# Attention rebuilt head by head, its output projection copied by ScalarE and added by transfers from GpSimd

## The chip, the core and the metric

The kernel runs on one core of a Trainium2 chip. The metric is the device time of one execution in microseconds. TensorE multiplies matrices out of SBUF into PSUM, VectorE and ScalarE work element by element (ScalarE has the exponential and the logarithm), GpSimd and SyncE (SP) mostly issue DMA transfers. Each engine works through its own queue in order, and semaphores tie the queues together.

## What is computed

A graph network of 1250 nodes with 512 features and 20000 edges, in two layers: a graph convolution with batch norm, a mixture of 16 experts (4 for each node), an attention over the edges, and a second mixture. The attention is the part that changes:

```python
qkv = x @ W_qkv.T + b_qkv                       # 8 heads of 64
scores = einsum('ehd,ehd->eh', Q[receivers], K[senders]) / sqrt(64)
ex = exp(scores - segment_max(scores)[receivers])
att = ex / segment_sum(ex)[receivers]
msg = segment_sum(att[:, :, None] * V[senders])
x = x + msg.reshape(n, 512) @ W_ff.T + b_ff     # x goes in layer-normed
```

An edge can occur several times, so the kernel works densely on all 1250 x 1250 pairs with a matrix of counts.

## The kernel before

The nodes lie in NT = 10 tiles of TP = 125 rows; `k.X` holds the running features, one row per partition, `k.XT` the normalised ones turned (4 blocks of 128 features). The stages `adjacency_stage`, `graph_stage`, `mixture_stage`, `attention_stage` and `feedforward_stage` run one after the other with a barrier behind each block. The adjacency stage leaves the counts `k.A16` (16-bit); the graph stage makes of them an additive mask `k.M` (L430: 0 where there is an edge, -1e30 where there is none) beside the aggregation L502.

The attention (from L917) loops four times over a pair of heads (`Fori(0, PAIRS)`). Each turn has three phases.

Projection: TensorE makes Q and K of both heads (L1101, float32, 24 instructions each) into the six banks `score` and `turn`, then V (L1112). ScalarE adds the bias and rounds to float32r (`Q`, `KHIGH`; L1063, L1069), VectorE keeps the remainders (L993, L999), so that a score product is two fast float32r products, K's high and low part against Q stacked over its remainder.

Units: 20 steps, one for each head and tile of receivers, written out as a pipeline over the queues. In step s TensorE does the scores of unit s (L1129, six products), the turning of unit s-2 (L1141, ten transposes into `turn`) and the product with V of unit s-3 (L1153, float32, 20 instructions of 96 columns). VectorE adds the mask and takes the row maximum (L1018), makes the exponent's shift of it (L1022), multiplies the exponential of unit s-1 by the counts and sums it (L1029), and divides the message of unit s-4 by that sum (L1048). ScalarE does the exponential of unit s (L1077) and copies the turned probabilities of unit s-2 out of PSUM (L1085). There is one score buffer: the scores of a unit wait for the mask of the unit before.

Output: the messages are turned (L1159), copied (L1089), multiplied with the pair's 128 rows of W_ff (L1168, float32), and VectorE adds the ten products to `k.X` (L1053). GpSimd only adds the bias of the projection to `k.X` (L983). SP loads the weights of the next pair behind the projection (L973 and `load_qkv`, L911) and W_ff and the biases behind the output products (`load_rest`, L964), so ScalarE's first instruction of a turn waits for W_ff's landing.

Of the kernel before, what the change touches and what calls it, by code (L numbers as in the profile page):

```python
# [26 lines left out]
NEG = -1.0e30  # L27
# [23 lines left out]
def adjacency_stage(nc, k, d):  # L51
# [9 lines left out]
    with ctx:  # L61
# [24 lines left out]
        nodes_i = k.M[:, 4:6, :].rearrange("p t c -> p (t c)").bitcast(I32)  # L86
        counts = [k.M[:, 2 * p:2 * p + 2, :].rearrange("p t c -> p (t c)").bitcast(F32) for p in range(2)]
# [26 lines left out]
        with nc.Block() as block:  # L114
# [187 lines left out]
            def _(act):  # L302
# [4 lines left out]
                def copy_counts(b, p):  # L307
                    act.wait_ge(block_mm, b + 1)
                    nc.scalar.activation(five(counts[p]), blocks5(pA[p][0:TP, 0:1280]), ACT.Copy).then_inc(counts_copied, 1)
                    nc.scalar.activation(k.A16[:, bass.ds(b, 1), :].rearrange("p o (a b) -> p (o a) b", b=250),  # L310
                                         blocks5(pA[p][0:TP, 0:1280]), ACT.Copy).then_inc(block_taken, 1)
# [95 lines left out]
def graph_stage(nc, k, d):  # L407
# [4 lines left out]
    with ctx:  # L412
# [6 lines left out]
        logit_mm, masked_out, agg_mm, agg_taken = sem("logit_mm"), sem("masked_out"), sem("agg_mm"), sem("agg_taken")  # L419
# [5 lines left out]
        with nc.Block() as block:  # L425
            @block.vector
            def _(dve):

                for t in range(NT):
                    nc.vector.tensor_scalar(k.M[:, t, :], k.A16[:, t, :], 0.0, NEG, ALU.is_equal, ALU.mult).then_inc(masked_out, 1)  # L430
# [234 lines left out]
def mixture_stage(nc, k, d):  # L665
# [13 lines left out]
    with ctx:  # L679
# [30 lines left out]
        with nc.Block() as block:  # L710
            @block.sync
            def _(sp):
                load_qkv(sp, k, d, 0)
# [197 lines left out]
def load_qkv(sp, k, d, i):  # L911

    for j in range(3):
        sp.dma_start(k.WQKV[:, j, :, :], d["qkv_w"].rearrange("(c p) f -> p c f", p=128)[:, :, bass.ds(128 * i + D * j, 128)]).then_inc(k.wqkv_in, 16)


def attention_stage(nc, k, d):  # L917
# [4 lines left out]
    sem = lambda n: nc.alloc_semaphore(name=n)  # L922
    PAIRS = HEADS // 2
    UNITS = 2 * NT
    SCALE = 1.0 / float(np.sqrt(DK))
    WIDE = 96
    with ctx:
        WFF = sb("WFF", [128, D], F32)
        BQK = sb("BQK", [128, 2], F32)
        BV = sb("BV", [TP, 128], F32)  # L930
        BFF = sb("BFF", [TP, D], F32)


        Q = [sb(f"Q{h}", [128, N], F32R) for h in range(2)]
        KHIGH = [sb(f"KHIGH{h}", [128, N], F32R) for h in range(2)]
        KLOW = [sb(f"KLOW{h}", [128, N], F32R) for h in range(2)]
        own = [slice(0, DK), slice(DK, 2 * DK)]
        other = [slice(DK, 2 * DK), slice(0, DK)]
        V = sb("V", [TP, NT, 128], F32)
        MASKED = [sb(f"MASKED{p}", [TP, N], F32) for p in range(2)]  # L940
        PROB = [sb(f"PROB{p}", [TP, N], F32) for p in range(3)]
        PROBT = [sb(f"PROBT{p}", [TP, NT, TP], F32) for p in range(2)]
        MSG = sb("MSG", [TP, NT, 2, DK], F32)
        MSGT = sb("MSGT", [128, N], F32)
        TOP = sb("TOP", [TP, UNITS], F32)
        SHIFT = sb("SHIFT", [TP, UNITS], F32)
        DEN = sb("DEN", [TP, 2, NT], F32)
        score = pb("score", [128, 1536], F32)
        turn = pb("turn", [128, 3, 512], F32)
        out_bank = [pb(f"out_bank{p}", [128, 512], F32) for p in range(2)]  # L950
        wff_in, bff_in, bff_added = sem("wff_in"), sem("bff_in"), sem("bff_added")
        proj_mm, v_done = sem("proj_mm"), sem("v_done")
        q_high, q_low, k_high, k_low = sem("q_high"), sem("q_low"), sem("k_high"), sem("k_low")
        scores_seen = sem("scores_seen")
        score_mm, masked, shift_done, exp_done, weighted = sem("score_mm"), sem("masked"), sem("shift_done"), sem("exp_done"), sem("weighted")
        prob_turned, prob_copied, msg_mm, msg_copied = sem("prob_turned"), sem("prob_copied"), sem("msg_mm"), sem("msg_copied")
        den_floored, den_inverted, msg_turned, msgt_copied = sem("den_floored"), sem("den_inverted"), sem("msg_turned"), sem("msgt_copied")
        ff_mm, ff_added = sem("ff_mm"), sem("ff_added")
        bank = lambda i: score[:, 512 * i:512 * (i + 1)] if i < 3 else turn[:, i - 3, :]

        with nc.Block() as block:
            @block.sync
            def _(sp):
                def load_rest(i):  # L964
                    sp.dma_start(BQK[:, :], d["qk_b"][bass.ds(i, 1)].rearrange("o (p j) -> p (o j)", p=128)).then_inc(wff_in, 16)
                    sp.dma_start(BV[:, :], d["v_b"][bass.ds(i, 1)].to_broadcast([TP, 128])).then_inc(wff_in, 16)
                    sp.dma_start(WFF[:, :], d["ff_w"][bass.ds(128 * i, 128), :]).then_inc(wff_in, 16)

                load_rest(0)
                sp.dma_start(BFF[:, :], d["ff_b"].rearrange("(a n) -> a n", a=1).to_broadcast([TP, D])).then_inc(bff_in, 16)  # L970
                with sp.Fori(1, PAIRS) as i:

# [815 lines left out]
```

## Time and profile before

| | |
|---|---|
| median of 3 runs | 1938.79 us (1938.78 to 1940.72) |
| span of the profiled execution | 1937.6 us, 24070 instructions |
| its own time | its span and about 1.2 us around it, if it is as long as the median |
| TensorE (PE) busy | 1591.8 us, 82% |
| VectorE (DVE) busy | 862.5 us, 45% |
| ScalarE (ACT) busy | 504.1 us, 26% |
| GpSimd (POOL) busy | 258.3 us, 13% |
| mean granted TensorE clock | 0.912 of full speed |

Busy shares are averages over five stages with different limits. What a change in one stage is worth has to be read in that stage's window: which engine is never idle there, and which wait ends last. In the profile PE stands for TensorE's products and PEld for its loads of weights, which overlap them; a form such as 125x500 is partitions by columns. The granted clock has two levels, 1.00 (2.4 GHz) and 0.50 (1.2 GHz); a window between the two mixes them.

### The profile page before, as it was taken

Reading aid. Unit: us, or ns where it says so; the run is one execution under the profiler, and the core shown is the slowest. Engines: PE = TensorE matmul, PEld = TensorE weight load, DVE = VectorE, ACT = ScalarE, POOL = GpSimd, SP = SyncE. Lnnn points to the kernel's source line nnn. Section 1 sums busy time; section 2 is a strip of 40 time slices with the busy share of each in tenths; the row PEclk is TensorE's granted clock in tenths of the full one; section 3 lists DMA queues with packets and bytes.
Section 4 is the critical chain, followed back from the end, with each engine's and each line's share of the span. In section 5 each row is a group of like instructions: output and inputs, shape, how many; then the busy total and the mean of one; then the engine's idle time right before and its main releaser. Section 6 shows DMA issues by size and latency. Waiting matters only on the chain. (4 is left out here: it accounts for less than half of the span.)

```text
span 1937.6 us, 24070 instructions
## 1 busy us (share of the span) xinstructions
PE 1591.8 (82%) x7774; PEld 1137.0 (59%) x7775; DVE 862.5 (45%) x1845; ACT 504.1 (26%) x815; POOL 258.3 (13%) x258
## 2 busy tenths in 40 slices
PE   2988899640999961799899998996999999999990
PEld 1565454520666640498597796794544687368870
DVE  3977402640111116576575574675721222034463
ACT  0123000200222211354353453552311111013240
POOL 0000200364011128300000000001221100000005
PEclk9999899555999985799999999998899999999995
DMA  3000000064455646100000000003332211036565
GB/s 95 0 0 0 1 0 0 2 175 128 155 197 200 209 138 161 43 17 1 25 1 9 17 2 9 1 1 104 131 94 76 76 33 44 0 130 215 164 227 170
DMA packets 88753, 147.91 MB, mean 76 GB/s; under 512 B 27639, under 2 KB 42475, under 8 KB 88666
## 3 DMA queue, kind: packets, MB, share of 16 engines
q0 software_dynamic: 41264, 73.75, 12.8%
q1 hardware_dynamic: 36521, 52.02, 8.5%
q10 hardware_dynamic: 10880, 20.97, 2.8%
q8 instruction: 55, 0.90, 0.2%
q14 instruction: 33, 0.26, 0.0%
HBM read 101.00 MB, written 45.58 MB: 76 GB/s over the span
## 5 line engine op out<-in xcount | busy, mean ns | idle before, releaser
L1153 PE MATMUL out_bank<-V,PROBT 125*125 125x96 f32 x1600 | 185.3, 271 | 0.0
L1153 PEld LDWEIGHTS out_bank<-V,PROBT 125*125 125x125 f32 x1600 | 180.7, 189 | 0.0
L1018 DVE CUSTOM_DVE_ANT_0 MASKED<-score,M 125x1250 f32<-125x1250 f32 x80 | 116.8, 1460 | 79.7 <-PE score L1129 79.6
L1077 ACT ACTIVATE PROB<-MASKED,SHIFT 125x1250 f32<-125x1250 f32 x80 | 107.2, 1340 | 171.5 <-DVE SHIFT L1022 169.5
L816 DVE COPY OUT<-mbank 128x512 f32<-128x512 f32 x54 | 37.3, 692 | 251.5 <-PE mbank L905 251.5
L1610 PE MATMUL fbank<-LATE,XT 128*125 128x512 f32 x320 | 144.0, 612 | 3.6 <-ACT XT L1523 2.0
L1029 DVE CUSTOM_DVE_ANT_0 PROB<-PROB,A 125x1250 f32<-125x1250 f32 x80 | 116.1, 1452 | 0.0
L270 PE MATMUL pA<-hot_src,hot_dst 125*125 125x500 bf16 (+1 forms) x576 | 110.5, 350 | 0.9 <-DVE hot_src L225 0.9
L1610 PEld LDWEIGHTS fbank<-LATE,XT 128*125 128x125 f32 x320 | 61.6, 194 | 82.4 <-issue 80.0
L905 PE MATMUL mbank<-W,HID 128*128 128x512 f32 x216 | 99.0, 601 | 13.3 <-ACT HID L855 13.3
L1141 PE MATMUL turn<-IDENT,PROB 125*125 125x125 f32 x800 | 101.9, 274 | 7.7 <-ACT PROBT L1085 5.6
L1085 ACT ACTIVATE PROBT<-turn 125x500 f32<-125x500 f32 (+1 forms) x240 | 105.3, 510 | 8.2 <-PE turn L1141 7.9
L225 DVE TENSOR_SCALAR hot_src<-nodes,src_e 125x1250 bf16<-125x1250 f16 x192 | 104.1, 542 | 0.0
L897 PE MATMUL mbank<-SLOTST,W 128*128 128x256 f32 x432 | 101.0, 388 | 1.2 <-ACT SLOTST L842 1.2
L1141 PEld LDWEIGHTS turn<-IDENT,PROB 125*125 125x125 f32 x800 | 94.4, 188 | 10.0 <-ACT PROBT L1085 7.1
L897 PEld LDWEIGHTS mbank<-SLOTST,W 128*128 128x128 f32 x432 | 83.9, 195 | 25.3 <-issue 13.1
L1129 PE MATMUL score<-KHIGH,Q 128*125 128x500 f32 (+1 forms) x240 | 91.1, 379 | 8.8 <-DVE KLOW L999 8.7
L270 PEld LDWEIGHTS pA<-hot_src,hot_dst 125*125 125x125 bf16 x576 | 72.8, 139 | 37.4 <-DVE hot_src L225 9.8
L502 PE MATMUL gbank<-AT,XN 125*128 125x500 f32 (+1 forms) x240 | 85.7, 519 | 9.3 <-PEq L114 9.3
L1129 PE MATMUL score<-KLOW,Q 128*125 128x500 f32 (+1 forms) x240 | 80.6, 352 | 0.0
L885 PE MATMUL mbank<-IDENT,SLOTS 128*128 128x128 f32 x224 | 30.0, 278 | 54.9 <-DMA SLOTS<-m_rows_in 54.9
L502 PEld LDWEIGHTS gbank<-AT,XN 125*128 125x128 f32 x240 | 45.9, 192 | 49.0 <-issue 47.3
(312 smaller groups left out, 2498.1 us busy)
## 6 DMA issues: line engine op xcount, KB each, us to landing
WRAW<-out_w POOLq DMA_DIRECT2D x18, 1024.0 KB, 7.5
W<-w POOLq DMA_DIRECT2D x32, 512.0 KB, 6.1
SLOTS<-m_rows_in SPq DMA_DIRECT2D x28, 512.0 KB, 4.3
LATE<-f_rows_in SPq DMA_DIRECT2D x28, 512.0 KB, 4.2
m_rows_out<-OUT ACTq DMA_DIRECT2D x27, 512.0 KB, 3.1
f_rows_out<-LATE ACTq DMA_DIRECT2D x13, 512.0 KB, 6.4
LATE<-in_w SPq DMA_DIRECT2D x4, 1024.0 KB, 11.8
WIN<-in_w SPq DMA_DIRECT2D x16, 256.0 KB, 3.1
```

Of the source, the lines that this page charges most:

```text
L225: nc.vector.tensor_scalar(hot_src[:, s * N:(s + 1) * N], nodes[:, :], src_e[:, bass.ds(t + s, 1)], None, ALU.is_equal).then_inc(hot_ready, 1)
L270: last = nc.tensor.matmul(blocks5(out), hot_dst[:, s * TP:(s + 1) * TP], five(hot_src[:, s * N + c0:s * N + c0 + w]), start=False, stop=Fa ...
L502: last = nc.tensor.matmul(bank[g % 6][:, 0:w], k.XN[:, s, c * 128:(c + 1) * 128], k.AT[:, s, c0:c0 + w], start=s == 0, stop=s == NT - 1)
L897: last = nc.tensor.matmul(hbank[h][:, 0:GROUP], W1[p][:, c, h * 128:(h + 1) * 128], SLOTST[:, c, :], start=c == 0, stop=c == DC - 1)
L1018: nc.vector.tensor_tensor_reduce(out=five(MASKED[u % 2][:, :]), in0=blocks5(score[0:TP, 0:1280]), in1=five(k.M[:, t, :]), scale=1.0, scala ...
L1029: nc.vector.tensor_tensor_reduce(out=PROB[u % 3][:, :], in0=PROB[u % 3][:, :], in1=k.A16[:, t, :], scale=1.0, scalar=0.0, op0=ALU.mult, op ...
L1077: nc.scalar.activation(PROB[u % 3][:, :], MASKED[u % 2][:, :], ACT.Exp, bias=SHIFT[:, u:u + 1], scale=SCALE).then_inc(exp_done, 1)
L1085: nc.scalar.activation(PROBT[u % 2][:, t0:t0 + n, :], turn[0:TP, g, 0:n * TP].rearrange("p (t n) -> p t n", n=TP), ACT.Copy).then_inc(prob ...
L1129: last = nc.tensor.matmul(blocks5(score[0:TP, col:col + w * 256 // 250]), Q[h][:, t * TP:(t + 1) * TP], five(K[h][:, c0:c0 + w]), start=pa ...
L1141: last = nc.tensor.transpose(turn[0:TP, g, t * TP:(t + 1) * TP], PROB[u % 3][:, (t0 + t) * TP:(t0 + t + 1) * TP], k.IDENT[0:TP, 0:TP])
L1153: last = nc.tensor.matmul(out_bank[u % 2][0:TP, 0:WIDE], PROBT[u % 2][:, q, :], V[:, q, (128 - WIDE) * h:(128 - WIDE) * h + WIDE], start=q ...
L1610: last = nc.tensor.matmul(bank[2 * (m % 3) + s][0:TP, :], XT[:, c, t * TP:(t + 1) * TP], WEX[:, c, H2 * s + 512 * h:H2 * s + 512 * (h + 1) ...
```

## The change

The loop over pairs is gone. The eight heads follow one another in one pipeline of UNITS = 80 units (10 for each head), written out on every queue. At the first unit of a head (`edge`) the projections of that head, and for every second head the V of two, are put into the score banks. The filling and emptying happens once.

The mask is now `k.NM` = (1e30 where there is no edge) - log(count), float32, so that the exponential of the masked scores already carries the count; the scores come out negated (Q's weights and bias are scaled by -1/8, by GpSimd), VectorE takes the minimum, ScalarE computes exp(min - x) and sums it in the same instruction (`accum_out`). The pass L1029, the shift L1022 and the 16-bit counts go. To build `k.NM`, the graph stage runs three VectorE passes and one logarithm on ScalarE for each tile where one VectorE pass stood.

The turned probabilities and V are split into float32r high and low parts: ScalarE copies the high part out of PSUM (`prob_first`), VectorE subtracts it from the same PSUM (`prob_rest`). V's parts lie side by side as 128 columns of weights, and the message comes out turned, high and low V in separate halves, for two units at once (250 columns). It is split in the same way (`message_first`, `message_rest`) and multiplied with W_ff's 64 rows of the head, held twice, in three float32r products a unit (`out`). ScalarE copies that product out of PSUM with the softmax's divisor as scale (`scale_out`), into one of two buffers, and GpSimd issues a transfer that adds the buffer to the rows of `k.X` (`accum_op=ALU.add`). VectorE's additions L1053 go.

The graph stage, on VectorE and (behind each copy of the aggregation) on ScalarE:

```diff
+                for t in range(NT + 1):
+                    if t < NT:
+                        if t >= 2:
+                            dve.wait_ge(mask_done, t - 1)
+                        nc.vector.tensor_scalar(LOGC[t % 2][:, :], k.NM[:, t, :], 1.0, None, ALU.max).then_inc(at_least_one, 1)
...
+                        if g < NT:
+                            act.wait_ge(at_least_one, g + 1)
+                            nc.scalar.activation(LOGC[g % 2][:, :], LOGC[g % 2][:, :], ACT.Ln).then_inc(logged, 1)
...
+    UNITS = HEADS * NT
+    TURN, MULTIPLY, OUT = 2, 4, 6
+    HALVES = [(0, 8), (8, 2)]
```

GpSimd's transfers:

```diff
+                def add_out(u):
+                    pool.wait_ge(ff_scaled, u + 1)
+                    if u >= NT:
+                        pool.wait_ge(out_added[u % 2], 16 * ((u - NT) // 2 + 1))
+                    pool.dma_start(k.X[:, u % NT, :], OUTS[u % 2][:, :], accum_op=ALU.add).then_inc(out_added[u % 2], 16)
```

VectorE's functions and the order of its queue:

```diff
+                def mask(u):
+                    dve.wait_ge(score_mm, u + 1)
+                    if u >= 3:
+                        dve.wait_ge(turned, 2 * (u - 3) + 2)
+                    nc.vector.tensor_tensor_reduce(out=five(PROB[u % 3][:, :]), in0=blocks5(score[0:TP, 0:1280]), in1=five(k.NM[:, u % NT, :]),
+                                                   scale=1.0, scalar=0.01 * FAR, op0=ALU.add, op1=ALU.min,
+                                                   accum_out=TOP[:, u:u + 1]).then_inc(masked, 1)
...
+                def prob_rest(u):
+                    if u >= 4:
+                        dve.wait_ge(msg_mm, u // 2 - 1)
+                    for i, (t0, n) in enumerate(HALVES):
+                        dve.wait_ge(prob_high, 2 * u + i + 1)
+                        nc.vector.tensor_tensor(pt_tiles(PTL, u, t0, n), turn_tiles(t0, n), pt_tiles(k.PTH, u, t0, n),
+                                                ALU.subtract).then_inc(prob_low, 1)
...
+                for s in range(UNITS + OUT):
+                    edge = s < UNITS and s % NT == 0
+                    if edge:
+                        if s % (2 * NT) == 0:
+                            v_bias(s // (2 * NT))
+                        qk_rest(s // NT)
+                    elif s < UNITS:
+                        mask(s)
+                    if s >= OUT and s % 5 == 1:
+                        invert(s - OUT)
+                    if s >= MULTIPLY + 1 and (s - MULTIPLY) % 2 == 1 and s - MULTIPLY - 1 < UNITS:
+                        message_rest((s - MULTIPLY) // 2)
+                    if TURN <= s < UNITS + TURN:
+                        prob_rest(s - TURN)
+                    if edge:
+                        mask(s)
```

The same of ScalarE:

```diff
+                def exponent(u):
+                    act.wait_ge(masked, u + 1)
+                    nc.scalar.activation(PROB[u % 3][:, :], PROB[u % 3][:, :], ACT.Exp, bias=TOP[:, u:u + 1], scale=-1.0,
+                                         accum_out=DEN[:, u:u + 1]).then_inc(exped, 1)
+
+                def scale_out(u):
+                    act.wait_ge(ff_mm, u + 1)
+                    act.wait_ge(den_step, 2 * (u // 5) + 2)
+                    if u >= 2:
+                        act.wait_ge(out_added[u % 2], 16 * (u // 2))
+                    nc.scalar.activation(OUTS[u % 2][:, :], ff[0:TP, :], ACT.Copy, scale=DEN[:, u:u + 1]).then_inc(ff_scaled, 1)
...
+                def prob_first(u):
+                    if u >= 4:
+                        act.wait_ge(msg_mm, u // 2 - 1)
+                    for i, (t0, n) in enumerate(HALVES):
+                        act.wait_ge(turned, 2 * u + i + 1)
+                        nc.scalar.activation(pt_tiles(k.PTH, u, t0, n), turn_tiles(t0, n), ACT.Copy).then_inc(prob_high, 1)
...
+                    elif s < UNITS:
+                        exponent(s)
+                    if s >= OUT:
+                        scale_out(s - OUT)
+                    if s >= MULTIPLY + 1 and (s - MULTIPLY) % 2 == 1 and s - MULTIPLY - 1 < UNITS:
+                        message_first((s - MULTIPLY) // 2)
+                    if TURN <= s < UNITS + TURN:
+                        prob_first(s - TURN)
+                    if edge:
+                        exponent(s)
```

The order of TensorE's queue, behind the projections of an edge:

```diff
+                    elif s < UNITS:
+                        scores(s)
+                    if s >= OUT:
+                        out(s - OUT)
+                    if MULTIPLY <= s < UNITS + MULTIPLY:
+                        multiply((s - MULTIPLY) // 2, (s - MULTIPLY) % 2)
+                    if TURN <= s < UNITS + TURN:
+                        transpose(s - TURN)
+                    if edge:
+                        scores(s)
```

On TensorE `scores(s)` waits for `masked` of unit s-1, `multiply` of two units for the rests of both, `out` for the message's rest and for `ff_scaled` of the unit before, `transpose` for its exponential and for the rests of the unit before it. `message_first` and `message_rest` are a copy and a subtraction of 128x250, once for two units. `invert` makes the reciprocals of five sums at a time. On GpSimd the scaling of the Q weights of head g stands ahead of the ten `add_out` of head g-1.

## Rows read from the trace of the kernel before

**Rows 1.** The chain that ended last: its first piece (start us, us, what).

```profile
1337.25 0.30 SPq L1264
```

**Rows 2.** Windows: attention and steady stretch; busy us per engine, PEclk, DMA share, GB/s.

```profile
790.40:1337.20 546.80, 514.06 (x3512) 437.51 (x3512) 347.55 (x764) 259.91 (x408) 12.29 (x10) 0.97 0.03 9
...
850.20:898.70 48.50, 48.50 (x397) 46.71 (x397) 36.41 (x89) 28.06 (x45) 0.00 (x0) 1.00 0.00 1
```

**Rows 3.** Timeline of one unit: start us, us, engine line op, tiles [idle before].

```profile
849.95 0.47 PE L1129 MATMUL score<-KHIGH,Q 128*125 128x500 f32 x1
...
850.16 1.31 ACT L1085 ACTIVATE PROBT<-turn 125x500 f32<-125x500 f32 x3
...
850.93 0.28 PE L1129 MATMUL score<-KHIGH,Q 128*125 128x250 f32 x1
...
851.05 0.28 PE L1129 MATMUL score<-KLOW,Q 128*125 128x250 f32 x1
...
851.17 1.25 PE L1141 MATMUL turn<-IDENT,PROB 125*125 125x125 f32 x10
...
851.55 1.46 DVE L1018 CUSTOM_DVE_ANT_0 MASKED<-score,M 125x1250 f32<-125x1250 f32 x1 [1.06 <-PE score L1129]
...
852.26 2.32 PE L1153 MATMUL out_bank<-V,PROBT 125*125 125x96 f32 x20
...
852.94 0.08 DVE L1018 DVE_READ_ACCUMULATOR2_ANT TOP<- 125x1 f32 x1
...
853.06 0.15 DVE L1022 TENSOR_SCALAR SHIFT<-TOP 125x1 f32<-125x1 f32 x1
...
853.33 1.34 ACT L1077 ACTIVATE PROB<-MASKED,SHIFT 125x1250 f32<-125x1250 f32 x1 [1.85 <-DVE SHIFT L1022]
...
854.36 0.47 PE L1129 MATMUL score<-KHIGH,Q 128*125 128x500 f32 x1
```

**Rows 4.** Waits in the attention: us in total, times, longest.

```profile
ACT PROB L1077 <- DVE SHIFT L1022: 169.5, 76, 5.9
```

**Rows 5.** The chain in the feed-forward: 24 products of 512 columns, float32r.

```profile
1724.76 5.47 PE fbank L1698 x24
```

**Rows 6.** Lines by form: shapes xcount | busy us, mean ns | idle before.

```profile
L1085 ACT ACTIVATE PROBT<-turn 125x500 f32<-125x500 f32 x160 | 83.8, 574 | 8.2 <-PE turn L1141 7.9
...
L1085 ACT ACTIVATE PROBT<-turn 125x250 f32<-125x250 f32 x80 | 30.4, 380 | 0.0
...
L1053 DVE TENSOR_TENSOR X<-X,score 125x512 f32<-125x512 f32 x40 | 27.6, 689 | 13.8 <-PE score L1168 13.8
...
L385 ACT ACTIVATE STD<-MV,EPSC 125x1 f32<-125x1 f32 x20 | 5.9, 295 | 89.8 <-DVE MV L372 89.8
...
L479 ACT ACTIVATE GAIN<-column_var,EPSC 125x512 f32<-125x512 f32 x1 | 0.7, 687 | 1.2 <-PE column_var L528 1.2
```

**Rows 7.** Timeline: projections of K and of V for two heads.

```profile
801.52 8.56 PE L1101 MATMUL turn<-XT,WQKV 128*128 128x500 f32 x24
...
809.91 3.65 PE L1112 MATMUL out_bank<-WQKV,XT 128*125 128x128 f32 x32
```

**Rows 8.** Landing of GpSimd's gathers L768 and L1347; GpSimd's first attention work.

```profile
DMA to landing us min/median/max: 5.4/5.7/6.3
...
DMA to landing us min/median/max: 5.5/7.1/8.9
...
797.18 12.29 POOL L983 TENSOR_TENSOR X<-X,BFF 125x512 f32<-125x512 f32 x10 [16.21 <-DMA BFF<-ff_b]
```

**Rows 9.** Window of the aggregation; ScalarE's table loads at L1063.

```profile
201.00:300.00 99.00, 98.17 (x269) 51.44 (x270) 16.93 (x14) 6.21 (x12) 14.47 (x10) 0.98 0.00 1
...
L1063 ACT ACT_TABLE_LOAD  x4: 1283/1283/1283, 795.3 to 1202.7; - x4
```

**Rows 10.** Windows of the adjacency stage, columns as in rows 2.

```profile
104.00:112.00 8.00, 5.99 (x35) 4.17 (x34) 6.56 (x21) 3.66 (x5) 0.00 (x0) 1.00 0.00 0
...
152.00:160.00 8.00, 6.05 (x28) 4.12 (x27) 5.06 (x16) 3.65 (x5) 0.00 (x0) 0.79 0.00 0
```

More of the change, by code:

```diff
@@ L956, in attention_stage @@
[L956 to L959, printed above, removed]
+        turn = pb("turn", [128, 1536], F32)
+        message = pb("message", [128, 512], F32)
@@ new lines, in project_qk @@
+                def project_qk(g):
+                    pe.wait_ge(zeroed_scaled, g + 3)
+                    if g:
+                        pe.wait_ge(masked, NT * g)
+                    for i, (c0, w) in enumerate(SPANS):
+                        if g % 2 == 0:
+                            pe.wait_ge(v_biased, 3 * (g // 2) + i + 1)
+                        for c in range(DC):
+                            last = nc.tensor.matmul(score[:, 512 * i:512 * i + w], k.WQK[g % 2][:, c, :], k.XT[:, c, c0:c0 + w],
+                                                    start=c == 0, stop=c == DC - 1)
+                        last.then_inc(proj_mm, 1)
@@ new lines, in scores @@
+                def scores(u):
+                    g, t = divmod(u, NT)
+                    if t == 0:
+                        pe.wait_ge(qk_high, 9 * g + 9)
+                        pe.wait_ge(qk_low, 6 * g + 6)
+                    else:
+                        pe.wait_ge(masked, u)
+                    for c0, w in SPANS:
+                        col = c0 * 256 // 250
+                        for part, K in enumerate((KHIGH, KLOW)):
+                            last = nc.tensor.matmul(blocks5(score[0:TP, col:col + w * 256 // 250]), Q[:, t * TP:(t + 1) * TP],
+                                                    five(K[:, c0:c0 + w]), start=part == 0, stop=part == 1)
+                    last.then_inc(score_mm, 1)
@@ new lines, in out @@
+                def out(u):
+                    p, g = u // 2, u // NT
+                    pe.wait_ge(msg_low, p + 1)
+                    pe.wait_ge(wff_low, g + 1)
+                    if u:
+                        pe.wait_ge(ff_scaled, u)
+                    mine = slice(TP * (u % 2), TP * (u % 2 + 1))
+                    for part, (M, W) in enumerate(((MTH, WFFH), (MTL, WFFH), (MTH, WFFL))):
+                        last = nc.tensor.matmul(ff[0:TP, :], M[p % 2][:, mine], W[g % 2][:, :], start=part == 0, stop=part == 2)
+                    last.then_inc(ff_mm, 1)
@@ new lines, in multiply @@
+                def multiply(p, second):
+                    h = p // (NT // 2) % 2
+                    if not second:
+                        pe.wait_ge(prob_low, 4 * p + 4)
+                        pe.wait_ge(v_low, p // NT + 1)
+                        if p:
+                            pe.wait_ge(msg_low, p)
+                    for q in range(5 * second, 5 * second + 5):
+                        for part, P in enumerate((k.PTH, PTL)):
+                            last = nc.tensor.matmul(message[:, 0:2 * TP], VS[:, q, h, :], P[p % 2][:, q, :],
+                                                    start=q == 0 and part == 0, stop=q == NT - 1 and part == 1)
+                    if second:
+                        last.then_inc(msg_mm, 1)
@@ L1739, in program @@
                 nc.all_engine_barrier()
-            k.WQKV = graph.enter_context(nc.sbuf_tensor("WQKV", [128, 3, DC, 128], F32))
+            k.WQK = [graph.enter_context(nc.sbuf_tensor(f"WQK{p}", [128, DC, 128], F32)) for p in range(2)]
+            k.WV = graph.enter_context(nc.sbuf_tensor("WV", [128, DC, 128], F32))
             mixture_stage(nc, k, d)
```

435 lines of the change are left out of this document (207 added, 228 removed).

## The prediction

> **What bounds the kernel now.** The chain that ended last was read first. It can be followed back only to the barrier between the attention and the feed-forward stage, and the first instruction behind that barrier starts at 1337.25 us [rows 1]. Nothing behind it is edited, so that part should keep its length, and the attention has to be read from its own windows. It fills 790.4 to 1337.2 us, 546.8 us, with TensorE busy for 514 of them; in the steady stretch TensorE is busy all the time [rows 2]. The timeline of one unit (one head, one tile of 125 rows) shows what fills it: the score products start at 849.95, the turning of the probabilities at 851.17, the products with V at 852.26, the next unit's score products at 854.36. That is 1.22 + 1.09 + 2.10 = 4.41 us a unit, in the order in which TensorE's queue is written [rows 3]. The waits agree: ScalarE's exponential waited 169.5 us in all for VectorE's shift [rows 4], so ScalarE has time to spare and TensorE none. So **the attention is bound by TensorE at 4.41 us a unit**; 80 units make 353 us, and the other 194 us are projections, output products and the filling and emptying of each of four loops.
>
> **The change, part by part.**
>
> TensorE's share of a unit. Score products and turning stay: 1.22 + 1.09. The products with V become 20 products of 250 columns for two units; two such products start 0.12 us apart (850.93 and 851.05) [rows 3], so 1.2 us a unit where 2.10 stood. New in each unit are three output products of 512 columns, 5.47 / 24 = 0.228 us each [rows 5], 0.68 us. Sum 4.19 us, a little less than now. Were TensorE still the bound, the change would pay; the next step says why I think it is not.
>
> The round between VectorE and ScalarE. In a step s that begins no head VectorE's queue holds mask(s), then prob_rest(s-2), then mask(s+1). ScalarE's holds exponent(s), scale_out(s-6), in every second step message_first, then prob_first(s-2). exponent(s) waits for mask(s), prob_rest(s-2) for prob_first(s-2), and each queue runs in order. So mask(s+1) stands behind prob_rest(s-2), which waits for a copy that stands on ScalarE behind exponent(s), which waits for mask(s): a closed round, whatever TensorE does. In the kernel before, VectorE's second pass took the exponential of the unit before, and there was no such round. Its length:
> - mask, from its start to the end of its accumulator read, 851.55 to 853.02: 1.47 us; handover to ScalarE, 853.21 to 853.33: 0.12 [rows 3].
> - exponent 1.34 [rows 3], and the read of its new accumulator, which no row shows. VectorE's takes 0.08 [rows 3], a one-column instruction on ScalarE 0.29 [rows 6]; I take 0.20, between them.
> - scale_out, 512 columns out of PSUM with a per-row operand: 0.69 as GAIN [rows 6], less 0.09 for each seam of back-to-back instructions (copies of 0.574, 0.574 and 0.380 took 1.31 together [rows 3, 6], so up to 0.1): 0.60. message_first, 250 columns: 0.38 - 0.09, in half of the steps: 0.15.
> - prob_first's first half, 1000 columns, extended from 250 (0.380) and 500 (0.574) [rows 6]: 0.96 - 0.09 = 0.87, and a handover of 0.05 (0 to 0.12).
> - prob_rest, 1000 and 250 columns, on the line through 512 columns (0.689 [rows 6]) and 1250 (1.46 [rows 3]), 1.045 ns a column: 1.20 + 0.42, less two seams like ScalarE's, 0.18, which no row of VectorE proves.
>
> Sum 1.47 + 0.12 + 1.34 + 0.20 + 0.60 + 0.15 + 0.87 + 0.05 + 1.20 + 0.42 - 0.18 = **6.24, say 6.25 us a unit**. With the short read, no handovers and all seams it is 5.95; with the long read, no seams on VectorE and a slower long copy 6.55. As 6.25 is more than 4.19, the round sets the pace: 80 x 6.25 = 500 us.
>
> Projections. Per head 24 instructions, 8.4 us (801.52 to 809.91), and per pair of heads 80 short ones at 3.65 / 32 us each, 9.1 us [rows 7]: 8 x 8.4 + 4 x 9.1 = 104 us. They need the score banks, so they stand between the last mask of one head and the first of the next. The round's remains (prob_rest of two units) run beside them, but the first mask of a head comes behind a copy and a rest, so I take nothing off; the lower end takes 14 us off.
>
> Filling and emptying, once instead of four times. Behind the last mask: exponent 1.5, turning 1.1, copies and rests 2.5, products 2.3, message copies 0.8, two outputs with their scaling 2.8, the transfer 5.7 (below), 16.7 us; some 3 us until the first mask: 20 us.
>
> The transfers that add. Each is a 250 KB row tile issued by GpSimd. Nearest rows: GpSimd's gathers of the same size, issue to landing 5.4 to 6.3 us in one loop, 5.5 to 8.9 in the other [rows 8]. The accumulation reads its target too; no row shows that price, from nothing to another full transfer (17.8 us on the slowest row). I take 5.7, as no compute engine takes part in either. scale_out(u) waits for the transfer of u-2; behind it on ScalarE stand message_first and prob_first, and so the whole round. But two units last 12.5 us, and 12.5 - 0.6 = 11.9 us is the point up to which the transfer is hidden. Removed are VectorE's 40 additions of 0.69 us [rows 6]; they fed the round nowhere.
>
> Queues that are passed. GpSimd scales the next head's weights behind add_out of the head before, free five steps (31 us) before TensorE wants them. At the start the bias arrives late as now (GpSimd's first addition waits until 797.18 [rows 8]), but TensorE's V projection runs meanwhile. SP loads each head's Q and K weights a head ahead.
>
> Graph stage. The additive mask becomes a logarithm: per tile three VectorE passes over 1250 columns and a ScalarE one, 10 x 3 x 1.46 = 44 and 10 x 1.34 = 13 us, beside the aggregation's 99 us, in which VectorE is busy 16.9 and ScalarE 6.2 [rows 9]. Cost nothing; without that cover some 30 us. One more table load, 1.28 [rows 9], lies on the path (back to the square root): 1.3 us.
>
> **Sum.** 500 + 104 + 20 = 624 against 546.8: +77; with the table load +78.5. The profiled execution's span is 1937.6; 1.2 us around it make the median of 1938.8. So 1937.6 + 78.5 + 1.2 = 2017, rounded up to 2018.
>
> **Rivals.**
> - *TensorE stays the bound* (faster). Place: VectorE's queue at prob_rest. If the copies were ready when mask ends, the unit would cost 4.19 us: 80 x 4.19 + 104 + 20 = 459, total 1852 us. For it: every engine's busy sum is below 4.2 us. Against it: the queues' order. It decides from the round's length: below (546.8 - 1.3 - 124) / 80 = 5.27 us a unit the kernel is faster, and my sum is 1.0 us above that, all its lower ends together still 0.7. 0.06, and 0.02 for a break-even.
> - *The clock falls.* TensorE would be busy 4.19 of 6.25 us, 67%. Rows of before: 5.99 of 8 us busy at a granted 1.00, full speed, and 6.05 of 8 at 0.79 [rows 10], so both occur nearby. At 1.2 GHz throughout, a unit costs TensorE 8.4 us, 80 x 8.4 + 124 = 796, 2190 us; a quarter of the time there costs 0.25 x 2.15 x 80 = 43 us, 2061. The Trainium skill (TensorE: Matmul & The Clock Gate, A second HAM failure mode: psum-queue depth-cycling) says that frequent short idle spells between groups of matmuls make the clock swing between its two levels. By that rule the quarter would be the sum; the first of the rows speaks against it, the second for it. 0.08.
> - *The accumulation binds.* Beyond a landing of 11.9 us each unit costs (landing + 0.6) / 2; at 17.8 that is 9.2 us, +236 us, 2254. For it: two reads and one write; against it: gathers at about half the limit. 0.10.
>
> **The numbers.** The round at 6.25 has 0.74. Its bounds (5.95 to 6.55: 24 us either way; 14 us less projection) give 1980 to 2042, and the range goes on to 2070 for part of the clock and of a slow transfer. Faster by over 0.2% (3.9 us, about what a measurement can tell) 0.06, within it 0.02, slower 0.92.
>
> **What would show it.** Score starts some 6.25 us apart in a head; VectorE idle before prob_rest on ScalarE's copy; ScalarE idle before exponent on mask; TensorE busy about two thirds; no wait of scale_out on a landing; masks of the graph stage without a stall. Units below 5.3 us, a clock at 0.50 within a head, or scale_out waiting for a transfer prove it wrong.

## The result: 4.2% slower, and the profile after

The changed kernel took 2020.74 us (median of 4 runs, 2019.22 to 2022.72) against 1939.6 (4 runs): ratio 1.0417, 95% interval 1.0402 to 1.0431. The profiled execution took 2022.72 us, its span is 2021.1. Of the 83.5 us by which the span grew, 84.2 lie in the attention; it starts 0.7 us later than before (791.19 for 790.46), and what stands behind it is 1.4 shorter.

Windows of the kernel after, columns as in [rows 2]: the whole attention; from its first to its last mask; from the last mask to the next stage.

```profile
791.20:1422.20 631.00, 507.69 (x2832) 420.43 (x2832) 302.93 (x469) 322.39 (x530) 88.59 (x101) 0.91 0.29 41
816.50:1387.70 571.20, 468.86 (x2636) 389.29 (x2635) 289.65 (x446) 304.91 (x501) 67.31 (x79) 0.92 0.29 40
1387.70:1422.20 34.50, 16.69 (x88) 13.77 (x88) 7.57 (x15) 10.77 (x19) 5.93 (x8) 0.78 0.45 57
```

TensorE, busy for 514 of 547 us in [rows 2], is busy for 508 of 631. No engine is full any more. The timeline shows what the time goes to; two steps of the last head, VectorE and ScalarE only (start us, us, ...):

```profile
1369.63 1.45 DVE L1068 CUSTOM_DVE_ANT_0 PROB<-score,NM 125x1250 f32<-125x1250 f32 x1
...
1371.13 1.34 ACT L1142 ACTIVATE PROB<-PROB,TOP 125x1250 f32<-125x1250 f32 x1 [2.77 <-DVE TOP L1068]
...
1372.37 0.19 ACT L1142 ACTIVATION_READ_ACCUMULATOR PROB<-PROB,TOP 125x1 f32 x1
1372.46 0.67 ACT L1150 ACTIVATE OUTS<-ff,DEN 125x512 f32<-125x512 f32 x1
1373.03 1.26 ACT L1163 ACTIVATE PTH<-turn 125x1000 fp32r<-125x1000 f32 x2
1374.13 1.52 DVE L1089 TENSOR_TENSOR PTL<-turn,PTH 125x1000 fp32r<-125x1000 f32 x2 [2.73 <-ACT PTH L1163]
1375.57 1.45 DVE L1068 CUSTOM_DVE_ANT_0 PROB<-score,NM 125x1250 f32<-125x1250 f32 x1
...
1378.40 0.67 ACT L1150 ACTIVATE OUTS<-ff,DEN 125x512 f32<-125x512 f32 x1
1378.97 0.37 ACT L1156 ACTIVATE MTH<-message 128x250 fp32r<-128x250 f32 x1
1379.23 1.27 ACT L1163 ACTIVATE PTH<-turn 125x1000 fp32r<-125x1000 f32 x2
...
1381.78 1.45 DVE L1068 CUSTOM_DVE_ANT_0 PROB<-score,NM 125x1250 f32<-125x1250 f32 x1
```

Read it as a chain: ScalarE sat idle for 2.77 us until mask was done, VectorE for 2.73 until the first piece of ScalarE's copy was done, and neither does anything else in that time. From mask to mask 5.94 us, and 6.21 in the step with message_first. The waits of the attention (us in total, times, longest) say the same of all 80 units. In the kernel before ScalarE waited for VectorE too [rows 4], but VectorE's mask waited for TensorE's scores (first row, of the kernel before; the others are of the kernel after):

```profile
DVE MASKED L1018 <- PE score L1129: 79.6, 72, 2.4
...
ACT PROB L1142 <- DVE TOP L1068: 220.2, 80, 3.9
DVE PTL L1089 <- ACT PTH L1163: 140.7, 80, 5.4
...
PE score L1233 <- DVE TOP L1068: 27.8, 22, 2.4
```

The groups by form (busy us, mean ns of one | idle before), for the prices that the prediction took from [rows 3, 6]:

```profile
L1142 ACT ACTIVATE PROB<-PROB,TOP 125x1250 f32<-125x1250 f32 x80 | 107.2, 1340 | 220.2 <-DVE TOP L1068 220.2
L1163 ACT ACTIVATE PTH<-turn 125x1000 fp32r<-125x1000 f32 x80 | 80.4, 1005 | 15.6 <-PE turn L1268 15.6
L1150 ACT ACTIVATE OUTS<-ff,DEN 125x512 f32<-125x512 f32 x80 | 53.6, 670 | 8.0 <-PE ff L1245 4.7 <-issue 1.7 <-DMA X<-OUTS 1.3
L1089 DVE TENSOR_TENSOR PTL<-turn,PTH 125x1000 fp32r<-125x1000 f32 x80 | 96.0, 1200 | 140.7 <-ACT PTH L1163 140.7
```

The third row settles the transfers: of all the time before 80 copies, ScalarE waited for a landing 1.3 us, once, in the drain. The accumulating transfers landed faster than the gathers of [rows 8]; all 80 of them, from issue:

```profile
DMA to landing us min/median/max: 3.8/3.9/5.3
```

### The profile page after: what moved, and what is told of

Read it like the earlier page. It is cut to its first block and busy times, and to the rows that moved or that the text cites. A ratio compares the mean times of both kernels' runs of the same rounds, so it can differ in the third digit from the quotient of the medians.

```text
span 2021.1 us, 22087 instructions
## 1 busy us (share of the span) xinstructions
PE 1587.4 (79%) x7094; PEld 1122.5 (56%) x7095; DVE 839.1 (42%) x1569; ACT 580.6 (29%) x948; POOL 332.9 (16%) x348
## 3 DMA queue, kind: packets, MB, share of 16 engines
q0 software_dynamic: 52784, 94.24, 20.5%
## 5 line engine op out<-in xcount | busy, mean ns | idle before, releaser
L1089 DVE TENSOR_TENSOR PTL<-turn,PTH 125x1000 fp32r<-125x1000 f32 (+1 forms) x160 | 121.9, 803 | 140.7 <-ACT PTH L1163 140.7
L1142 ACT ACTIVATE PROB<-PROB,TOP 125x1250 f32<-125x1250 f32 x80 | 107.2, 1340 | 220.2 <-DVE TOP L1068 220.2
L1024 POOL DMA_DIRECT2D X<-OUTS x80 | 67.7, 847 | 527.1 <-ACT OUTS L1150 521.9
L1257 PE MATMUL message<-PTH,VS 125*128 125x250 f32 x400 | 112.1, 311 | 42.1 <-DVE PTL L1089 31.1
L1068 DVE CUSTOM_DVE_ANT_0 PROB<-score,NM 125x1250 f32<-125x1250 f32 x80 | 116.1, 1451 | 23.2 <-PE score L1233 23.2
L1268 PE MATMUL turn<-IDENT,PROB 125*125 125x125 f32 x800 | 116.1, 299 | 4.0 <-DVE PTL L1089 2.0
L1257 PEld LDWEIGHTS message<-PTH,VS 125*128 125x128 f32 x400 | 84.6, 211 | 58.9 <-DVE PTL L1089 43.9
L1268 PEld LDWEIGHTS turn<-IDENT,PROB 125*125 125x125 f32 x800 | 108.9, 214 | 7.3 <-issue 7.3
L1257 PE MATMUL message<-PTL,VS 125*128 125x250 f32 x400 | 108.6, 302 | 0.0
L1163 ACT ACTIVATE PTH<-turn 125x1000 fp32r<-125x1000 f32 (+1 forms) x160 | 101.6, 691 | 15.6 <-PE turn L1268 15.6
```

What stands on the lines that cost most here:

```text
L1068: nc.vector.tensor_tensor_reduce(out=five(PROB[u % 3][:, :]), in0=blocks5(score[0:TP, 0:1280]), in1=five(k.NM[:, u % NT, :]), scale=1.0, s ...
L1089: nc.vector.tensor_tensor(pt_tiles(PTL, u, t0, n), turn_tiles(t0, n), pt_tiles(k.PTH, u, t0, n), ALU.subtract).then_inc(prob_low, 1)
L1142: nc.scalar.activation(PROB[u % 3][:, :], PROB[u % 3][:, :], ACT.Exp, bias=TOP[:, u:u + 1], scale=-1.0, accum_out=DEN[:, u:u + 1]).then_in ...
L1257: last = nc.tensor.matmul(message[:, 0:2 * TP], VS[:, q, h, :], P[p % 2][:, q, :], start=q == 0 and part == 0, stop=q == NT - 1 and part == 1)
L1268: last = nc.tensor.transpose(turn_tile(t), PROB[u % 3][:, t * TP:(t + 1) * TP], k.IDENT[0:TP, 0:TP])
```

## The experiments

The theory: VectorE and ScalarE wait for each other in a closed round, and its length sets the pace. Rivals: TensorE with a falling clock sets it; the copy and the transfers that the change is named after set it; GpSimd's transfers hold something up. All kernels are the changed kernel with one edit; for each the table gives the regular steps (mask to mask, without and with message_first), the sum of the 72 steps that lead into no new head, the sum of the 7 that do (with projections), the drain (last mask to the next stage's first instruction), and the median. The columns from steps to drain are start times of the profile's rows, subtracted. The kernels ran in groups, each beside the kernel before: that took 1941.2 us in the group of vector_adds, exp_last, out_thrice and three_queues, 1938.2 in that of pool_adds, scale_last, first_first and thirds, and 1936.0 in that of three_thirds, three_pool and three_vector. Across groups the last column is the one to compare.

| kernel | steps | sum of 72 | sum of 7 | drain | median us | to the kernel before (interval) |
|---|---|---|---|---|---|---|
| as changed | 5.94, 6.21 | 435.3 | 135.8 | 34.5 | 2020.7 | 1.0417 (1.0402 to 1.0431) |
| vector_adds | 5.36, 5.63 | 404.2 | 135.9 | 22.7 | 1978.9 | 1.021 (1.0183 to 1.0237) |
| scale_last | 5.36, 5.63 | 403.5 | 141.1 | 38.9 | 2004.3 | 1.0358 (1.033 to 1.0386) |
| thirds | 5.58, 5.85 | 403.3 | 130.9 | 32.5 | 1985.5 | 1.0249 (1.023 to 1.0267) |
| first_first | 5.1 to 10.6 | 527.8 | 150.3 | 41.7 | 2127.6 | 1.096 (1.0919 to 1.1) |
| exp_last | 5.1, 4.08 | 355.8 | 135.6 | 32.0 | 1937.1 | 0.9975 (0.9962 to 0.9989) |
| out_thrice | 5.94, 6.21 | 427.4 | 148.4 | 38.2 | 2029.0 | 1.0453 (1.0435 to 1.047) |
| pool_adds | 5.94, 6.21 | 434.5 | 136.7 | 26.9 | 2015.2 | 1.0404 (1.0386 to 1.0423) |
| three_queues | 3.45, 4.74 | 297.2 | 137.0 | 29.2 | 1877.9 | 0.9673 (0.9657 to 0.9689) |
| three_thirds | 3.77, 4.42 | 295.5 | 137.1 | 28.7 | 1879.2 | 0.9702 (0.9684 to 0.9719) |
| three_pool | 3.45, 4.74 | 295.7 | 137.1 | 21.9 | 1871.7 | 0.9668 (0.965 to 0.9687) |
| three_vector | 3.76, 4.42 | 298.6 | 140.9 | 21.4 | 1882.0 | 0.9726 (0.9709 to 0.9742) |

**TensorE given more to do: out_thrice.**

```diff
-                    for part, (M, W) in enumerate(((MTH, WFFH), (MTL, WFFH), (MTH, WFFL))):
+                    for again in range(3):
+                        for part, (M, W) in enumerate(((MTH, WFFH), (MTL, WFFH), (MTH, WFFL))):
...
```

> Each of the three output products is issued three times (the last pass starts the sum anew, so the values stay): six more products of 512 columns, 1.37 us more TensorE work a unit, 109 us in all. By the round: regular steps stay at 5.94 and 6.21, since TensorE's 5.6 us still fit; at the eight edges and in the drain the work lies on the path, some 14 us: 2035 or less, and a fuller TensorE may keep its clock up, which would show how much the dips cost. If TensorE sets the pace: 109 us more, 2130.

Measured 2029.0: 109 us of TensorE work cost 8. From the second head on, every step from a head's fifth is 5.94 or 6.21 within 0.02, so TensorE does not set the pace. The edges and the drain, where its work lies on the path, grow by 13 and 4 us. The run also bears on what the clock costs. Window between first and last mask of out_thrice, to set beside 0.92 above:

```profile
816.80:1392.60 575.80, 521.12 (x3069) 439.54 (x3070) 289.65 (x446) 304.48 (x501) 67.31 (x79) 0.98 0.28 39
```

In the kernel as changed eleven of those steps took 6.27 to 6.98 us, and each of the eleven holds a stretch of over 3 us at the granted clock of 0.50; here none does, and the 72 steps add up to 427.4 us instead of 435.3. By that the dips cost some 8 us between the masks. They cost it only where TensorE's lateness reaches the round: in thirds (below) eight of the same steps hold such a stretch, and none of them lasts over 5.77 us, where 5.58 is regular.

**What the change is named after: vector_adds, pool_adds.** In vector_adds VectorE adds the scaled output to the rows from PSUM, behind the inverse; in pool_adds GpSimd adds the scaled tile itself.

```diff
 vector_adds
-                    nc.scalar.activation(OUTS[u % 2][:, :], ff[0:TP, :], ACT.Copy, scale=DEN[:, u:u + 1]).then_inc(ff_scaled, 1)
-                    pool.dma_start(k.X[:, u % NT, :], OUTS[u % 2][:, :], accum_op=ALU.add).then_inc(out_added[u % 2], 16)
+                    nc.vector.scalar_tensor_tensor(out=k.X[:, u % NT, :], in0=ff[0:TP, :], scalar=DEN[:, u:u + 1], in1=k.X[:, u % NT, :],
+                                                   op0=ALU.mult, op1=ALU.add).then_inc(ff_scaled, 1)
 pool_adds
-                    pool.dma_start(k.X[:, u % NT, :], OUTS[u % 2][:, :], accum_op=ALU.add).then_inc(out_added[u % 2], 16)
+                    pool.tensor_tensor(k.X[:, u % NT, :], k.X[:, u % NT, :], OUTS[u % 2][:, :], ALU.add).then_inc(out_added[u % 2], 16)
```

> The part that the change is named after is undone: VectorE adds the scaled output projection to the rows in one pass out of PSUM, right behind the inverse of the denominators and ahead of prob_rest; scale_out and the adding transfers are gone. By the round (VectorE and ScalarE waiting for each other): ScalarE's 0.67 us copy, 0.58 from start to start, leaves the round and VectorE's add lies beside the exponential, so regular steps go from 5.94 and 6.21 to about 5.4 and 5.6 us, some 40 us in all: 1980 us, still 40 slower than the kernel before. If the copy and the transfers were the whole cause of the loss, the time would come back to about 1940. If TensorE set the pace, nothing would change: 2020.

> GpSimd adds the scaled tile to the rows itself, with a tensor_tensor of 125 x 512 (about 1.2 us, as its ten bias additions take), where it issued an accumulating transfer; ScalarE's copy and all waits stay. By the round the transfers are hidden (landing 3.9 us, two units last 12): regular steps stay 5.94 and 6.21, and only the end gains, the last landing against an addition, some 3 us, up to 7: 2013 to 2018. If scale_out or the rows waited for transfers, more than 20 us would come off. If GpSimd's additions slow VectorE down, up to 10 us more than the kernel as changed: 2030.

vector_adds: 1978.9, with each regular step 0.58 us shorter, as the copy's place in the round says. VectorE's timeline shows why its own addition is free: it lies behind mask, where VectorE would wait for ScalarE.

```profile
1343.20 1.45 DVE L1055 CUSTOM_DVE_ANT_0 PROB<-score,NM 125x1250 f32<-125x1250 f32 x1
1344.57 0.08 DVE L1055 DVE_READ_ACCUMULATOR2_ANT TOP<- 125x1 f32 x1
1344.57 0.75 DVE L1086 SCALAR_TENSOR_TENSOR X<-ff,DEN,X 125x512 f32<-125x512 f32 x1
1346.42 0.42 DVE L1069 TENSOR_TENSOR MTL<-message,MTH 128x250 fp32r<-128x250 f32 x1 [1.10 <-ACT MTH L1148]
```

The total came out as forecast from other parts, though: the 72 steps gave 31 us, not 40, and the drain 12. pool_adds: 2015.2, steps unchanged, drain 7.6 us shorter in the profiled execution; the medians alone do not separate it from the kernel as changed (the intervals of 1.0404 and 1.0417 overlap). So the named part costs about 40 of the 81 us (1.0417 against 1.021), the transfers in it only what lies behind the last unit; the rest of the loss is the round without it.

**The order of ScalarE's queue: exp_last, scale_last, first_first.** The calls of a step, in order:

```diff
-as changed:   exponent, scale_out, message_first, prob_first
+exp_last:     scale_out, message_first, prob_first, exponent
+scale_last:   exponent, message_first, prob_first, scale_out
+first_first:  prob_first, exponent, scale_out, message_first
```

> Only the order of ScalarE's queue is changed: scale_out, message_first, prob_first, then the exponential, in each step; the same instructions. By the round: prob_rest(s-2) no longer waits for exponent(s) and so not for mask(s); the round is open, what is left is TensorE's queue (transposing stands last in it) and ScalarE's own 3.8 us a unit. From the durations of this kernel's rows I get units near 4.7 us, about 95 us less: 1925, faster than the kernel before. If TensorE at its dipping clock set the pace (507 us busy in the attention's 631), the order of ScalarE's queue would change little: 2000 to 2020.

> ScalarE's queue in the order exponential, message_first, prob_first, scale_out: the copy out of PSUM is moved behind the copies for which VectorE waits, nothing else. By the round 0.58 us a regular step comes off, as when the copy was taken away, 5.36 and 5.63, some 40 us: 1980; at the edges, and because the next out product waits for scale_out, part of it may come back, up to 1997. If the round is not the cause: 2020.

> ScalarE's queue in the order prob_first, exponential, scale_out, message_first. prob_first is now ahead of the exponential, as in the order that opened the round, but scale_out and message_first are behind it. Then message_rest on VectorE, which stands ahead of prob_rest, waits for message_first behind the exponential behind mask: the round is closed through another pair, and TensorE's transposing (behind the out products, which wait for message_rest) joins it. From the rows' durations units of about 7.3 us on the mean, some 65 us more: 2085. If it were enough to have prob_first ahead of the exponential, it would be near 1925 as with the exponential last.

exp_last: the same instructions, 83.6 us less, and level with the kernel before (0.25% faster). That is the plainest proof: with the round opened the loss is gone. ScalarE's exponential now waits for mask at 10 units, where it waited at 80 for 220.2 us:

```profile
ACT PROB L1142 <- DVE TOP L1068: 26.3, 10, 3.9
```

The time is 12 us above what was expected: the 72 steps take 4.94 us on the mean, not 4.7. scale_last takes 0.58 off each regular step, as vector_adds does, but TensorE now waits for the copy 62 times before its output products, and edges and drain grow by 5 and 4 us: 2004.3, 7 above what was expected at most. In first_first prob_first is ahead of the exponential, and the kernel is 107 us slower. Waits of first_first between the masks:

```profile
ACT PTH L1163 <- PE turn L1268: 314.3, 76, 6.4
DVE MTL L1082 <- ACT MTH L1156: 206.7, 37, 7.4
```

VectorE's message_rest waits for message_first, and ScalarE's copy for TensorE's turning: the round has closed through TensorE, as expected. The mean step was right (527.8 / 72 = 7.3), the total not: against 6.05 as changed this makes 92 us, not 65, and edges and drain add 22 in the profiled execution.

**The pieces: thirds.**

```diff
-    HALVES = [(0, 8), (8, 2)]
+    HALVES = [(0, 4), (4, 4), (8, 2)]
...
```

The counts that the waits name follow from it.

> prob_first, prob_rest and the transposing go in pieces of 4, 4 and 2 tiles of 125 columns where they went in 8 and 2: the same columns, one instruction more on each engine. In the round only prob_first's first piece stands ahead of prob_rest: 500 columns instead of 1000, 0.43 us less by these copies' rows (1.005 and 0.574), against one more instruction's fixed cost on VectorE, about 0.1: regular steps near 5.6 and 5.9, some 25 us less: 1995. If busy time counted, it would be longer: one more instruction on two engines, 2030.

Measured 1985.5, regular steps 0.36 shorter. That is 35 us less where 25 were expected: the 72 steps give 32, of which 0.36 each makes 26 and the missing long steps about the rest; the edges give 5. VectorE's rests start after 500 columns of copy instead of 1000:

```profile
1333.12 1.45 DVE L1068 CUSTOM_DVE_ANT_0 PROB<-score,NM 125x1250 f32<-125x1250 f32 x1
...
1337.19 1.59 DVE L1089 TENSOR_TENSOR PTL<-turn,PTH 125x500 fp32r<-125x500 f32 x3 [2.31 <-ACT PTH L1163]
1338.70 1.45 DVE L1068 CUSTOM_DVE_ANT_0 PROB<-score,NM 125x1250 f32<-125x1250 f32 x1
```

VectorE was busy longer (1.59 us for 1.52) and the step is shorter: the length of the round counts, not the busy time.

**All three queues in order: three_queues, and the edits again on top of it.**

```diff
-ScalarE: exponent, scale_out, message_first, prob_first
+ScalarE: prob_first, scale_out, exponent, message_first
-VectorE: mask, invert, message_rest, prob_rest
+VectorE: mask, invert, prob_rest, message_rest
-TensorE: scores, out, multiply, transpose
+TensorE: scores, transpose, out, multiply
```

> The same instructions in another order on three queues: ScalarE prob_first, scale_out, exponent, message_first; VectorE mask, inverse, prob_rest, message_rest; TensorE scores, transposing, out products, products with V. By the round: no closed round is left, TensorE's 4.2 us is nearly the bound, units near 4.3 us, about 130 us less: 1888, some 2.7% faster than the kernel before. If the clock falls further because of other gaps on TensorE, up to 1930. If transfers or the copy limited the change, no more than 20 us would come off.

> The orders of three_queues with the pieces of 4, 4 and 2 tiles of thirds. With VectorE and ScalarE waiting for each other the finer pieces took 0.36 us off every step (35 us in all). If three_queues has opened the round, so that TensorE sets the pace at 4.1 us a unit, they take nothing off a step: 1878, give or take 5, apart from some 2 us in the drain. If a part of the round is still there, up to 25 us come off: 1853.

> The orders of three_queues with GpSimd's own additions of pool_adds in place of the accumulating transfers. In pool_adds the steps stayed and the drain went from 34.5 to 26.9 us. If the transfers are hidden here too, although two units last only 8.2 us (a landing of 3.9 and a copy of 0.67 need 4.6), again only the end gains: 5 to 8 us, 1871. If the shorter units make scale_out wait for landings, 20 us or more come off. If GpSimd's additions slow VectorE's now denser passes: above 1878.

> The orders of three_queues with VectorE's addition of vector_adds: ScalarE prob_first, exponential, message_first; VectorE mask, inverse, prob_rest, addition, message_rest; no copy on ScalarE and no transfers. In the closed round the part that the change is named after cost 0.58 us a step. If TensorE now sets the pace, that copy is hidden, and taking it away gives only what vector_adds gained outside the steps (drain 22.7 instead of 34.5 us, first mask 2.5 earlier): some 14 us, 1864. If the addition makes VectorE late (1.53 + 1.52 + 0.69 + 0.21 = 3.95 us a unit beside TensorE's 4.1): 1880 to 1900. If the copy still cost 0.58 in every step, 40 us and more would come off: 1835.

three_queues: 1877.9 us (1888 was expected), 3.3% faster than the kernel before, with every instruction of the change. A window of three_queues, columns as in [rows 2]:

```profile
1000.00:1020.00 20.00, 20.00 (x142) 18.52 (x142) 16.04 (x26) 16.27 (x29) 5.16 (x6) 1.00 0.54 75
```

TensorE is busy in all 20 us, at the full clock, as in the steady stretch of [rows 2], and a pair of units takes 4.74 + 3.45 = 8.19 us, 4.10 a unit. With the bound moved to TensorE, the edits that shortened the round do nothing to a pair: 8.19 in three_thirds, 8.18 in three_vector. What is left is the end: in the profiled execution three_pool's drain is 7 us shorter. Whether it is the faster kernel is not shown: its median of 1871.7 is 3.3% under the kernel before in its group, as three_queues is in its own (0.9668 and 0.9673). In three_vector the expected 14 us did not come. Its drain is 8 us shorter, but the addition stands before mask at the start of each head (edges +4, 0.55 each), and the earlier first mask that the expectation took from vector_adds was chance: it came at 814.1 to 817.8 us in these kernels without a pattern. So VectorE's addition gains nothing over the copy with its transfers once the round is open, where in the closed round it gained some 40 us: the spans of the profiled executions are 1876.4 and 1877.3, but that is the fastest of three_vector's four runs, and against the kernel before it is the slower one (0.9726 and 0.9673, the intervals apart).

## Why the prediction was right

It said 2018 us, in a range of 1980 to 2070, for the measured 2020.74, and named the cause that the runs show. Step by step:

- *TensorE's share, 4.19 us a unit.* Measured where TensorE is the bound: 4.10. Right; and so was the statement that it is not the bound of the changed kernel (out_thrice).
- *The closed round.* Right, shown by exp_last, thirds and vector_adds. Its length was forecast as 6.24 us. By the two steps shown above: mask with handover 1.50 (forecast 1.59), the exponential with its accumulator read 1.33 (1.54: the row of the read says 0.19, but the next instruction starts 0.09 after it), scale_out 0.57 (0.60), message_first 0.27 in half of the steps (0.29), prob_first to the start of prob_rest 1.10 (0.92: VectorE starts only when the whole 1000-column copy of 1.005 us is done, so no seam is to be taken off there, and the handover is 0.1), prob_rest 1.44 (1.44). Mean 6.08. Two errors of 0.2 in opposite directions; the total was better than its terms, which is luck.
- *Between first and last mask* the forecast had 79 x 6.25 and the projections of seven heads, 86, together 580; measured 571.2. The 72 steps took 435.3 for 450, the seven edges 135.8 for 130. The first step of each head takes 3 to 4 us, as its round begins without rests to wait for, and the steps in which a head's weights are split 6.5 to 7.7; the sum forgot both kinds.
- *Filling*: 20.5 us forecast (3 and the first projections), 25.4 measured (791.19 to 816.56). The late bias was covered, as forecast: VectorE's first addition waited 10.5 us for GpSimd, but TensorE was still at V's products and went on to Q and K without a pause. V's products took 11.4 us instead of 9.1, at a granted clock of 0.50 from 791 to 795; and the 3 us behind the last projection were 5.6, as the scores waited 3.1 us for VectorE's remainder of K and ran at 0.50 again (814.0 to 816.6). Nothing stood in the forecast for the clock here.

```profile
791.23 11.35 PE L1207 MATMUL score<-WV,XT 128*125 128x128 f32 x80 [0.93 <-PEq L725]
...
799.48 0.69 DVE L1053 TENSOR_TENSOR V<-score,BV 125x512 f32<-125x512 f32 x1 [10.51 <-POOL BQK L1018]
...
802.42 8.56 PE L1219 MATMUL score<-XT,WQK 128*128 128x500 f32 x24
...
814.10 0.75 PE L1233 MATMUL score<-KHIGH,Q 128*125 128x500 f32 x1 [3.12 <-DVE KLOW L1061]
```

- *Emptying* is the term that was most wrong: 6.25 + 16.7 = 23 us forecast from the last mask, 34.5 measured. The forecast followed unit 79 alone. In the queues its turning stands behind unit 78's turning and rests and behind products of earlier units, and TensorE, idle for 3.0 and 1.1 us before it, runs at half speed for some 6 us (PEclk 0.50 in the last row below). The last transfer adds to it: 9.0 us from its issue to the next stage, where 5.7 were forecast. The profile of the kernel after, from the last mask on, and a window of it:

```profile
1387.72 1.45 DVE L1068 CUSTOM_DVE_ANT_0 PROB<-score,NM 125x1250 f32<-125x1250 f32 x1
...
1390.46 0.19 ACT L1142 ACTIVATION_READ_ACCUMULATOR PROB<-PROB,TOP 125x1 f32 x1
...
1396.36 2.30 PE L1268 MATMUL turn<-IDENT,PROB 125*125 125x125 f32 x10
...
1401.15 1.25 PE L1268 MATMUL turn<-IDENT,PROB 125*125 125x125 f32 x10
...
1413.13 0.84 POOL L1024 DMA_DIRECT2D X<-OUTS  x1 [1.16 <-ACT OUTS L1150]
1422.15 0.30 SPq L1381 DMA_DIRECT2D ROW<-ln_scale  x1
...
1394.00:1400.00 6.00, 5.94 (x25) 5.64 (x26) 0.56 (x2) 1.28 (x2) 0.82 (x1) 0.50 0.48 66
```

  Unit 79's turning starts 10.5 us behind the end of the exponential that it needs (1401.15 for 1390.65), and the one before it takes 2.30 us instead of 1.25.
- *The transfers* were taken at 5.7 us and hidden up to 11.9. They landed in 3.9 and were hidden even in three_queues, where a pair of units lasts 8.19: there scale_out waits for a landing three times, 4.6 us in all, and only in the drain. Right.
- *Graph stage*: 1.3 us more ahead of the attention were forecast; measured 0.7.
- *The rival of the falling clock* was half right. The clock did dip in the middle of heads. Two neighbouring windows, with TensorE busy 5.8 and 5.6 of 8 us, and the longest of the eleven long steps:

```profile
984.00:992.00 8.00, 5.83 (x27) 5.00 (x26) 4.38 (x6) 4.31 (x7) 0.84 (x1) 0.58 0.27 34
992.00:1000.00 8.00, 5.59 (x35) 4.53 (x33) 4.84 (x8) 3.87 (x8) 1.75 (x2) 1.00 0.41 47
...
1138.10:1145.10 7.00, 6.81 (x29) 6.41 (x30) 2.92 (x6) 3.28 (x5) 0.84 (x1) 0.56 0.27 32
```

  At 0.58, 6.7 of the 8 us are at the lower of the two levels, 1.2 GHz. The Trainium skill (TensorE: Matmul & The Clock Gate, A second HAM failure mode: psum-queue depth-cycling) tells of a bf16 kernel in which frequent short idle spells between groups of matmuls make the clock swing between the levels; the trace agrees so far as the clock swings here too, between 0.58 and 1.00 in these windows, and swings less in out_thrice, where TensorE idles less (0.98 for 0.92). Its price was forecast as 43 us for a quarter of the time. The mean of 0.92 between the masks is 16% of the time at half speed (0.08 / 0.5), for which that price would be 27 us, and out_thrice shows 8: with TensorE off the round, a slower TensorE mostly uses up its own slack. The prediction had also named a clock at 0.50 within a head as a sign that it is wrong. The sign came, and the round set the pace all the same; it was no good sign.
- *Two sums beside the forecast* were wrong and touch nothing: the margin of all lower ends together is 0.5 us a unit, not 0.7, if the 14 us off the projections are counted, and the 2190 us at half speed throughout left the projections at full speed (104 us more).

The sum: filling +5, middle -9 and emptying +11 turn the 624 us forecast into 631. The cause was right; that the time came out within 3 us is in part luck, as these misses cancel.

## What to carry to other kernels

Before an engine's busy sum is compared, walk the queues: from an instruction to what it waits for on another engine, from there to what stands ahead of that in its own queue, and so on. If the walk comes back to the same instruction one step earlier, as from mask over prob_rest, prob_first and exponent to the mask before, each step lasts as long as the whole round in a row, however idle each engine looks. An operation that is off a busy engine can still be on the round; where it stands in its queue (the same addition behind mask costs nothing, the same copy ahead of prob_first 0.58 us a step) decides its price. Once the order is right, TensorE's sum sets the steps, and what can still be shortened is its sum and the two ends.

## What was not expected of the hardware

- An accumulating transfer of 250 KB between two places in SBUF, issued by GpSimd, landed in 3.9 us, faster than GpSimd's gathers of the same size from [rows 8] (5.4 to 8.9), though it reads its target as well. The gathers fetch rows by an index from device memory, so the two differ in more than the addition.
- The end of it costs more than its landing. The last transfer was issued at 1413.13 and landed 4.3 us later by the profile; the next stage's first instruction starts at 1422.15, 4.7 us after that. With GpSimd's own addition in its place the next stage starts 0.6 us after the addition's end. The 4.7 us are the same, within 0.01, in all eight traces with these transfers; no run shows what they are.
- GpSimd's 80 additions did not slow the passes of VectorE's round. In pool_adds, by form:

```profile
L1024 POOL TENSOR_TENSOR X<-X,OUTS 125x512 f32<-125x512 f32 x80 | 102.6, 1283 | 490.6 <-ACT OUTS L1150 458.2 <-issue 32.4
...
L1089 DVE TENSOR_TENSOR PTL<-turn,PTH 125x1000 fp32r<-125x1000 f32 x80 | 96.0, 1200 | 139.5 <-ACT PTH L1163 139.5
```

  1200 ns as without them, and as long beside an addition as alone. The Trainium skill (GPSIMD Engine Reference, Specifications) puts contention on VectorE instructions in a 2-port mode or with two SBUF inputs; these have one input in PSUM and one in SBUF, and the rows agree. No run shows the contrary case for two SBUF inputs, as VectorE's splits of weights and of V (the passes with two) never fell beside an addition. One small pass did suffer: of three_pool's 16 steps on the sums DEN (125x5, L1074), the one beside an addition took 0.84 us, the others 0.165. It is a single case, and its cause is not shown.
